# A fourth lane for the next tile's input norm and pooled sums, and a first attention lane that opens with the pooled product

**Profile.** How to read it: one execution, slowest core, us unless ns; L and a number is a source line. 1 busy time by engine, 2 the same in 40 slices (tenths; PEclk the granted TensorE clock), 3 DMA queues, 4 the chain that set the end, 5 groups by cost and what they waited for, 6 DMA issues and landing times.

```text
span 1563.4 us, 41469 instructions
## 1 busy us (share of the span) xinstructions
PE 1411.4 (90%) x16706; PEld 1172.8 (75%) x16706; DVE 966.3 (62%) x3696; ACT 742.5 (47%) x2134; POOL 385.1 (25%) x616
## 2 busy tenths in 40 slices
PE   5688998989999898999989899998989999898946
PEld 3467796868869696886969688796968779695835
DVE  5655757666575766656575765657576665755533
ACT  1254535546453554645354464645445454534421
POOL 2031405032140503223050412305041230503010
PEclk8799999999999999999999999999999999997977
DMA  9400101010010101001010100101010000000000
GB/s 278 160 32 1 33 4 33 2 35 3 5 33 5 32 2 34 3 4 33 4 33 1 35 3 5 33 4 33 1 35 2 11 26 5 3 5 1 2 5 5
DMA packets 29126, 38.44 MB, mean 25 GB/s; under 512 B 12926, under 2 KB 23080, under 8 KB 28936
## 3 DMA queue, kind: packets, MB, share of 16 engines
q1 hardware_dynamic: 28936, 35.80, 7.4%
HBM read 33.69 MB, written 2.10 MB: 23 GB/s over the span
## 4 chain that ended last, share of the span: by engine, by line
PE 65%; DVE 16%; ACT 13%; issue 4%; POOL 1%; DMA 1%; SPq 1%; POOLq 0%; DVEq 0%
PE psx L531 28%; PE psx L748 5%; PE psx L948 5%; PE psx L884 5%; PE psx L816 3%; PE psx L695 3%; PE psx L754 2%; PE psx L742 2%; PE psx L623 2%; ACT LB L1057 2%; ACT LA L988 2%; PE psx L576 2%; DVE LA L1244 1%; PE psx L733 1%; ACT mask L1036 1%
## 5 line engine op out<-in xcount | busy, mean ns | idle before, releaser
L1057 ACT ACTIVATE LB<-LB,stat_b 128x257 f32<-128x257 f32 x256 | 128.5, 504 | 110.1 <-DVE stat_b L1355 109.1
L1355 DVE CUSTOM_DVE_ANT_0 LB<-mask,psx 128x257 f32<-128x257 f32 x256 | 104.8, 420 | 70.1 <-PE psx L748 69.6
L748 PE MATMUL psx<-LB 128*128 128x257 f32 x512 | 140.0, 396 | 1.3 <-DVE XN_b L1372 1.0
L419 POOL TENSOR_TENSOR ve_c<-ve_c,mhalf 128x1 f32<-128x1 f32 x32 | 17.3, 539 | 475.8 <-DVE ve_c L1225 475.8
L531 PE MATMUL psx<-KR,LB 128*128 128x64 f32 x1024 | 130.2, 270 | 0.8 <-DVE XN_b L1372 0.7
L531 PEld LDWEIGHTS psx<-KR,LB 128*128 128x128 f32 x1024 | 124.9, 192 | 2.0 <-issue 0.7
L884 PEld LDWEIGHTS psx<-LC 32*32 32x32 f32 x7680 | 85.1, 109 | 44.9 <-issue 19.7
L884 PE MATMUL psx<-LC 32*32 32x32 f32 x7680 | 103.1, 198 | 10.2 <-DVE LC L1488 3.4
L419 POOL TENSOR_TENSOR ve_a<-ve_a,mhalf 128x1 f32<-128x1 f32 x64 | 35.2, 550 | 264.6 <-DVE ve_a L1225 263.4
L531 PE MATMUL psx<-W1m,XNT_c 128*128 128x176 f32 x512 | 100.1, 318 | 0.0
L531 PE MATMUL psx<-XNT_a,W 128*128 128x128 f32 x768 | 97.9, 278 | 1.6 <-DVE LA L1317 1.1
(11 more groups left out here) (256 smaller groups left out, 3280.6 us busy)
## 6 DMA issues: line engine op xcount, KB each, us to landing
CT<-in_ctxT SPq DMA_DIRECT2D x32, 514.0 KB, 4.5
xin<-in_x SPq DMA_DIRECT2D x16, 128.0 KB, 4.7
LB<-in_W_o SPq DMA_DIRECT2D x1, 2048.0 KB, 11.1
out<-XC SPq DMA_DIRECT2D x16, 128.0 KB, 1.7
W1m<-in_W1T SPq DMA_DIRECT2D x1, 1408.0 KB, 6.4
W2m<-in_W2T SPq DMA_DIRECT2D x1, 1408.0 KB, 10.4
W3m<-in_W3T SPq DMA_DIRECT2D x1, 1408.0 KB, 14.0
segi<-in_itok SPq DMA_DIRECT2D x64, 0.5 KB, 3.8
```

Source lines behind the costliest of these rows:

```text
L419: pool.tensor_tensor(ve[lane][:, 1:2], ve[lane][:, 0:1], mhalf[:, 0:1], ALU.pow).then_inc(s[f"ln_rstd_{lane}"], 1)
L748: mm(PB[:, q, 0:T], QT[:, b, (2 * pb + q) * P:(2 * pb + q + 1) * P], KT[:, b], start=True, stop=True).then_inc(s["s_ps"], 1)
L1057: act.activation(EX[k % 2][:, q], EX[k % 2][:, q], ACT.Exp, bias=stat["b"][:, m:m + 1], scale=-1.0, accum_out=stat["b"][:, m + 2:m + 3]).t ...
L1355: dve.tensor_tensor_reduce(EX[k % 2][:, q], mask[:, k // 2], PB[:, q, 0:T], -1.0, 3e38, ADD, ALU.min, stat["b"][:, m:m + 1]).then_inc(s["s ...
```

**Starting point.**

- median of 3 runs: 1567.48 us (1562.50 to 1571.04)
- the profiled execution: 1565.23 us, span of its trace 1563.4 us
- PE busy: 1411.4 us, 90% of the span
- PE weight loads (overlap with matmuls): 1172.8 us, 75%
- DVE busy: 966.3 us, 62%
- ScalarE (ACT) busy: 742.5 us, 47%
- GpSimd (POOL) busy: 385.1 us, 25%
- chain that ended last: PE 65%, DVE 16%, ACT 13%, issue 4%
- DMA queue of SyncE: 35.80 MB, 7.4% of 16 engines

**Task.**

```python
    x = x + _L0_xattn_ref(_layernorm(x), ctx_2048, ...)        # scan over the context, projected, averaged over time
    x = x + _L0_attn_ref(_layernorm(x), ...)                   # scores of feature by feature, softmax
    x = x + _L0_ffn_ref(_layernorm(x), ...)                    # ternary weights
    x = x + _L1_xattn_ref(_layernorm(x), ctx_2048, itok, ...)  # 16 heads on compressed keys, rope
    x = x + _L1_attn_ref(_layernorm(x), ...)                   # short convolution, gated delta rule
    x = x + _L1_ffn_ref(_layernorm(x), ...)                    # 2 of 8 experts

def _L0_xattn_ref(Z, kv, decay, W_in, b_in, W_out, b_out, gamma, beta):
    K = sigmoid(decay); x = kv @ W_in.T + b_in
    states = scan(s = K * s + x_t)
    y = Z + mean(states @ W_out.T + b_out, over time)
    return (y - mu) / sqrt(var + 1e-5) * gamma + beta
```

**Modification.** The input norm's statistics and scaling, the addition of the bias and the pooled terms leave lane a for a lane d, which uses VectorE and GpSimd alone and has no PSUM. Its stages stand between the experts and the convolution in the round, ahead of lane a's opening for the same tile. The products of the terms go to two buffers of their own in turn, and the replicated sums to one of their own. Lane a opens with `a.norm_in` (on PE the last key row and the pooled product), then the keys, in swapped banks, between the steps of the norm chain. On SyncE the loads of x, context and indices are issued separately, and the context of tile 1 ahead of the wait for the ternary weights. Whether an engine's stage of another lane comes ahead of lane a's is set by the new list.

```diff
 TURNS = """
-a.krope2 b.qT3 c.lt1 a.krope3 a.at0_0 a.at0_1 a.krope a.klrope c.lz2 b.s0 c.lt2 b.s1 b.p0 b.p0_1 c.apply0
...
-b.p6_1 c.m5 b.o5 c.m6 b.p7 b.p7_1 b.o6 c.m7 c.gT0 b.o7 c.gT1 c.gT2 c.down0 b.oT_last c.down1 b.up0 b.up1
-c.down2 c.stats0 c.scale0 a.up1 a.up1_1 a.up2 c.norm5 a.up2_1 c.qkv0 c.qkv1 c.gba a.down0 c.softplus c.decay
-a.down1 a.down2 b.stats c.conv_a b.kl b.keysT0 b.keysT1 c.decays c.conv_b b.kleftT b.scale0 b.mask c.silu
-a.keys0 c.natural a.keys1 b.normq a.scale0 c.kqT c.dts a.kleft b.qc c.unit a.norm_in b.q0 a.scale1 c.kqT_1
-b.rope0 a.stats2 a.scale2 c.gram b.q1 b.rope1 c.mask b.q2 a.norm0 a.krope0 b.rope2 a.krope1 b.q3 a.qk0 b.rope3
-a.v0 c.lz0 b.qT0 a.s0_0 c.lt0 b.qT1 c.lz1 a.s0_1 b.qT2
...
+c.m6 b.p6_1 b.o5 d.stats a.scale3 c.m7 c.gT0 b.p7 b.p7_1 b.o6 c.gT1 a.normf c.gT2 b.o7 c.down0 a.up0 a.up0_1
+b.oT_last c.down1 d.pool0 b.up0 b.up1 c.down2 a.up1 c.stats0 c.scale0 a.up1_1 a.up2 d.pool1 d.scale c.norm5
+a.up2_1 c.qkv0 c.qkv1 d.rep c.gba c.softplus a.down0 a.down1 a.down2 c.decay b.stats b.kl b.keysT0 b.keysT1
+b.kleftT c.conv_a c.decays b.scale0 b.mask c.conv_b c.silu a.norm_in a.keys0 b.normq c.natural b.qc a.scale1
+a.stats2 a.keys1 c.kqT c.dts c.unit b.q0 a.scale2 b.rope0 b.q1 b.rope1 b.q2 c.kqT_1 a.norm0 a.krope0 c.gram
+c.mask a.krope1 a.qk0 a.v0 c.lz0 b.rope2 a.s0_0 c.lt0 b.q3 b.rope3 b.qT0 c.lz1 b.qT1 a.s0_1 c.lt1 b.qT2
...
@@ buffers @@
-        prod = view(LA, 0, DC * BT, T)
-        crep = view(LA, 2100, DC, BT, S)
-        ytmp = view(LA, 2400, D)
+        prod = [sb(f"prod{k}", [P, T]) for k in range(2)]
+        crep = sb("crep", [P, DC, BT, S])
+        ytmp = XN["d"][:]
@@ SyncE @@
+            sp.wait_ge(s["keys_ps"], 2)
+            sp.wait_ge(s["pool_terms"], DC * BT)
+            load_ctx(1)
+
             sp.wait_ge(s["ternary"], 3)
...
             for t in range(TILES):
-                if t + 1 < TILES:
-                    sp.wait_ge(s["residual_ps_a"], nth(t, 0, 3))
-                    sp.wait_ge(s["pool_terms"], nth(t))
+                if 0 < t < TILES - 1:
+                    sp.wait_ge(s["residual_a"], nth(t - 1, 0, 3))
+                    load_x(t + 1)
+                if 0 < t < TILES - 1:
+                    sp.wait_ge(s["keys_ps"], nth(t, 1, 2))
+                    sp.wait_ge(s["pool_terms"], nth(t, DC * BT - 1, DC * BT))
                     load_ctx(t + 1)
@@ PE @@
             def lane_a(t):
-                if t == 0:
-                    pe.wait_ge(s["ld_ctx"], 32)
+                yield "a.norm_in"
+                pe.wait_ge(s["ld_ctx"], 32 * t + 32)
+                if t > 0:
+                    pe.wait_ge(s["ffn"], nth(t - 1, 2, 3))
+                chunks(PA[0:BT, 0, D:D + P], lambda c: CT[:, c, :, T - 1], lambda c: WK[:, c], DC)
+                pe.wait_ge(s["pooledrep"], nth(t))
+                chunks(PA[:, 0, 0:D], lambda c: crep[:, c].rearrange("p b s -> p (b s)"), lambda c: Wc[:, c],
+                       DC).then_inc(s["residual_ps_a"], 1)
                 for half in range(2):
                     yield f"a.keys{half}"
                     if half == 0:
-                        pe.wait_ge(s["ld_ctx"], 32 * t + 32)
                         if t > 0:
                             pe.wait_ge(s["residual_a"], nth(t - 1, 2, 3))
+                    else:
+                        pe.wait_ge(s["kleft"], nth(t))
...
-                yield "a.kleft"
-                ...
-                yield "a.norm_in"
-                ...
-                yield "a.norm0"
-                pe.wait_ge(s["keys_ev"], nth(t, 1, 2))
+                yield "a.norm0"
+                pe.wait_ge(s["keys_ev"], nth(t, 0, 2))
@@ VectorE @@
+            def lane_d(t):
+                u = t % 2
+                terms = DC * BT
+                yield "d.stats"
+                norm_stats(t, "d", 0, xin[u][:], ld_xin[u], 16 * (t // 2) + 16)
+                for c in range(DC):
+                    yield f"d.pool{c}"
+                    if c == 0:
+                        dve.wait_ge(s["ld_ctx"], 32 * t + 32)
+                        if t > 0:
+                            dve.wait_ge(s["pooledrep"], nth(t - 1))
+                    for b in range(BT):
+                        k = c * BT + b
+                        if k > 1:
+                            dve.wait_ge(s["pool_terms"], nth(t, k - 2, terms))
+                        dve.tensor_tensor_reduce(prod[k % 2][:], CT[:, c, b], coef[:], 1.0, 0.0, MUL, ADD,
+                                                 pooled[:, k:k + 1]).then_inc(s["pool_terms"], 1)
+                yield "d.scale"
+                if t > 0:
+                    dve.wait_ge(s["residual_a"], nth(t - 1, 0, 3))
+                norm_scale(t, "d", 0, xin[u][:])
+                dve.wait_ge(s["ln_x_d"], nth(t))
+                dve.tensor_tensor(ytmp, XN["d"][:], biasrep[:], ADD).then_inc(s["ysum"], 1)
+                yield "d.rep"
+                dve.wait_ge(s["pool_terms"], nth(t, terms - 1, terms))
+                if t > 0:
+                    dve.wait_ge(s["residual_ps_a"], nth(t - 1, 0, 3))
+                dve.tensor_copy(crep[:].rearrange("p c b s -> p (c b) s"),
+                                pooled[:].unsqueeze(2).to_broadcast([P, terms, S])).then_inc(s["pooledrep"], 1)
             def lane_a(t):
-                for c in range(DC):
-                    yield f"a.keys{c}"          # norm_stats(xin), 8 tensor_tensor_reduce, crep
-                ...
-                yield "a.scale0"
-                norm_scale(t, "a", 0, xin[u][:])
+                yield "a.norm_in"
                 dve.tensor_tensor(xbeta, xin[u][:], beta[:], ADD).then_inc(s["xbeta"], 1)
-                dve.wait_ge(s["ln_x_a"], nth(t, 0, 4))
-                dve.tensor_tensor(ytmp, XN["a"][:], biasrep[:], ADD).then_inc(s["ysum"], 1)
```

More of the change, by code:

```diff
@@ L34 @@
 TURNS = """
-a.krope2 b.qT3 c.lt1 a.krope3 a.at0_0 a.at0_1 a.krope a.klrope c.lz2 b.s0 c.lt2 b.s1 b.p0 b.p0_1 c.apply0
-a.s0_2 c.apply1 b.s2 b.p1 a.s0_3 b.p1_1 c.apply2 b.o0 c.apply3 c.onorm b.s3 a.at0_2 b.p2 b.p2_1 c.onorm_scale
-b.o1 a.at0_3 c.oT b.s4 c.out b.p3 b.p3_1 b.o2 a.av0 c.scale1 c.norm6 b.s5 b.p4 b.p4_1 c.route c.route_probs
-c.m0 a.av0_T b.o3 c.m1 a.av0_out b.s6 c.m2 a.scale3 c.m3 c.m4 b.p5 b.p5_1 a.normf b.o4 a.up0 b.s7 a.up0_1 b.p6
-b.p6_1 c.m5 b.o5 c.m6 b.p7 b.p7_1 b.o6 c.m7 c.gT0 b.o7 c.gT1 c.gT2 c.down0 b.oT_last c.down1 b.up0 b.up1
-c.down2 c.stats0 c.scale0 a.up1 a.up1_1 a.up2 c.norm5 a.up2_1 c.qkv0 c.qkv1 c.gba a.down0 c.softplus c.decay
-a.down1 a.down2 b.stats c.conv_a b.kl b.keysT0 b.keysT1 c.decays c.conv_b b.kleftT b.scale0 b.mask c.silu
-a.keys0 c.natural a.keys1 b.normq a.scale0 c.kqT c.dts a.kleft b.qc c.unit a.norm_in b.q0 a.scale1 c.kqT_1
-b.rope0 a.stats2 a.scale2 c.gram b.q1 b.rope1 c.mask b.q2 a.norm0 a.krope0 b.rope2 a.krope1 b.q3 a.qk0 b.rope3
-a.v0 c.lz0 b.qT0 a.s0_0 c.lt0 b.qT1 c.lz1 a.s0_1 b.qT2
+b.p2_1 c.onorm_scale b.o1 a.at0_3 c.oT b.s4 b.p3 b.p3_1 b.o2 c.out a.av0 b.s5 b.p4 c.scale1 a.av0_T b.p4_1
+b.o3 a.av0_out c.norm6 b.s6 c.route c.route_probs b.p5 c.m0 b.p5_1 c.m1 c.m2 c.m3 c.m4 b.o4 c.m5 b.s7 b.p6
+c.m6 b.p6_1 b.o5 d.stats a.scale3 c.m7 c.gT0 b.p7 b.p7_1 b.o6 c.gT1 a.normf c.gT2 b.o7 c.down0 a.up0 a.up0_1
[4 more added lines that the diff above has]
+c.mask a.krope1 a.qk0 a.v0 c.lz0 b.rope2 a.s0_0 c.lt0 b.q3 b.rope3 b.qT0 c.lz1 b.qT1 a.s0_1 c.lt1 b.qT2
+a.krope2 c.lz2 b.qT3 a.krope3 a.at0_0 c.lt2 a.at0_1 b.s0 c.apply0 b.s1 a.krope b.p0 b.p0_1 b.s2 a.klrope
+c.apply1 a.s0_2 b.p1 b.p1_1 c.apply2 b.o0 c.apply3 a.s0_3 a.at0_2 c.onorm b.s3 b.p2
 """.split()
@@ L106 @@
 ld_const ld_x0 ld_xk ld_xs prep_pool ld_f0 ld_a0 ld_xw ld_s ld_m ld_ctx prep_ps prep_act prep_dve prep_done ternary
-ln_stats_a ln_stats_b ln_stats_c ln_mv_a ln_mv_b ln_mv_c ln_var_a ln_var_b ln_var_c ln_rstd_a ln_rstd_b ln_rstd_c
-ln_x_a ln_x_b ln_x_c lnT_ps_a lnT_ps_b lnT_ps_c lnT_a lnT_b lnT_c residual_ps_a residual_ps_b residual_ps_c
+ln_stats_a ln_stats_b ln_stats_c ln_var_a ln_var_b ln_var_c ln_rstd_a ln_rstd_b ln_rstd_c
+ln_x_a ln_x_b ln_x_c ln_stats_d ln_var_d ln_rstd_d ln_x_d lnT_ps_a lnT_ps_b lnT_ps_c lnT_a lnT_b lnT_c residual_ps_a residual_ps_b residual_ps_c
 residual_a residual_b residual_c
@@ L117 @@
 """.split()
-FIRST = {"a": "a.keys0", "b": "b.stats", "c": "c.stats0"}
+FIRST = {"d": "d.stats", "a": "a.norm_in", "b": "b.stats", "c": "c.stats0"}
 def order_of(turns):
@@ L195, in view @@
             return v
-        LANES = "abc"
+        LANES = "abcd"
         st = {n: sb(f"st_{n}", [P, 6]) for n in LANES}
@@ L201, in perceiver_kernel @@
         ve = {n: sb(f"ve_{n}", [P, 2]) for n in LANES}
-        stat = {n: sb(f"stat_{n}", [P, 64]) for n in LANES}
+        stat = {n: sb(f"stat_{n}", [P, 64]) for n in "abc"}
         XN = {n: sb(f"XN_{n}", [P, D]) for n in LANES}
-        XNT = {n: sb(f"XNT_{n}", [P, DC, P]) for n in LANES}
+        XNT = {n: sb(f"XNT_{n}", [P, DC, P]) for n in "abc"}
         XA = sb("XA", [P, D])
@@ L315, in nth @@
             return n * t + k + 1
-        LNS = {"a": 4, "b": 1, "c": 2}
```

(79 more changed lines are left out.)

**After the run.** Change in run time: -4.8%.

The kernel after takes 1491.51 us (median of 4 runs, 1491.08 to 1491.79); the kernel before, beside it, took 1566.68 us. The ratio is 0.952, with a 95% interval of 0.9493 to 0.9546: 75 us faster, where 35 us were forecast and the range ended at 1508 us.

The account below looks back on a forecast made before the run. The prediction took lane a's opening as bound by chains through VectorE and the rest of the round by TensorE. Waits of 27 and 13 us won, less 10, give 30; with 5 at the start, 1567.5 - 30 - 5 is 1532 us, range 1508 to 1558.

Parts of the forecast that it names:

- the opening of each round was bound by chains through VectorE, and the rest by TensorE: Around lane a's opening, 4.8 us of TensorE's 20.5 us idle behind VectorE chains; TensorE busy 69.65 of the next 70 us.
- VectorE's moved work is free in its new place: Norm statistics, pooled sums, scaling and replication move where VectorE has some 30 us to spare a round, off the path.
- The matmul work stays the same, so only idle time can be won: On TensorE: the change leaves matmul work as it was, so the forecast counts gains from idle time only.
- the wait for lane c's activation: Largest TensorE idle, 38.5 us in 16 times, ahead of lane c's transposition; 70%, 27 us, to go through filling work.
- the wait for lane a's norm: Second TensorE idle, 25.6 us; half, 13 us, to go by an earlier chain start and half the keys as cover.
- The wait ahead of lane c's gram matrices: Third TensorE idle, 14.2 us behind lane c's gram copy; to stay, since that chain is not shortened by itself.
- The 10 us to be given back for lane c's chain: Loss of 10 us, because lane c's chain from activation to masks has to fit into the shorter opening.
- the early context load: At the start, tile 1's context loads ahead of the large weights, saving about 5 us of the keys' wait.
- The way to the other side: Lane c's chain starts later and ends last each round: 0.8 us in each of 16 rounds, 1580 us; chance of slower 0.06.

**Why the direction was right and the size was not.**

The main cause of the 75 us is the new order on TensorE in lane a's opening: the pooled product first, half of the keys behind it, and only then the transposition that waits for lane c's activation. Putting the product alone behind half of the keys, that transposition and the query compression took the kernel from 1491.5 to 1566.9 us, all of the gain. Putting only that half of the keys behind the transposition took it to 1546.1 us, so both places count and their losses don't add up. With the new order in the opening and the old list elsewhere the kernel took 1499.2 us. Lane d (the next tile's norm and sums, taken out of the opening) is the condition and by itself the smaller part: with lane d and the old order it took 1544.5 us, and with lane d's work back in the opening under the new order 1625.0 us. In single rounds the steps are 90.2 to 90.6 us before, 88.6 with lane d at full clock (90.0 and more where the clock fell), 85.9 with the new opening and 85.4 with the rest of the new list. How much of the 75 us the new order would bring at half clock was not measured.

The prediction was faster, 1532 us, with a range of 1508 to 1558; the direction held and the range did not.

- That the opening of each round was bound by chains through VectorE, and the rest by TensorE, was right. The opening went from 19.85 to 14.75 us and the rest stayed at 70.7 us. Eight added matmuls in the old opening changed nothing (1571.1 us, ratio 1.0009): TensorE then waited 0.92 us for the replicated sums. VectorE freed of that work, in the old order, shortened a round by 1.8 us where the clock stayed at full.
- That VectorE's moved work is free in its new place was right: the rest of the round has 3.9 us more of it at the same length.
- "The matmul work stays the same, so only idle time can be won" is the step that failed. TensorE's idle time fell by 39.3 us, near the 35 forecast, and its busy time, put at nothing, by 34.1 us with the same 16706 matmuls. By the estimate from the mean granted clocks (0.951 and 0.966) the clock makes up at most 26 us of the 34, and the rest stays open. Before, the granted clock was 0.50 behind the wait of 2.2 us for lane c's activation; after, the wait is 1.3 us and the clock stays at 1.00 through the opening. The granted clock of 0.92 in the opening, against 1.00 in the rest, stood among the rows ahead of the prediction and was not used.
- What the clock is worth depends on what else binds. In the kernel before, full clock by eight added matmuls a tile brought nothing. With VectorE freed and the old order, rounds at full clock took 88.6 to 88.8 us and rounds in which it fell 90.0 to 91.3; added matmuls brought 3 us in all (1544.5 to 1541.7), as only 5 of 14 rounds had lost it. With the new order and the product put later, rounds took 87.9 to 88.2 us at full clock and mostly 91.9 to 92.8 behind the fall, and added matmuls brought 37 us (1566.9 to 1529.6); the later start of the norm chain is the other 38. The Trainium skill, in "TensorE: Matmul & The Clock Gate", section "HAM oscillation — how this bites in real kernels", advises for thin matmuls with a wait in each pass of the loop to restructure the loop so that TensorE stays warm. The traces agree that the clock is lost and won round by round: the second half of the keys took 3.02 us before and 1.95 us after. In the kernel before, though, winning it back brought no time, as VectorE's chain ended last there.
- The single waits were mis-sized. Of the wait for lane c's activation 27 us were to go and 14.9 went (38.5 to 23.6). Of the wait for lane a's norm 13 us were to go and 15.2 went. The wait ahead of lane c's gram matrices, 14.2 us, was to stay and fell to 1.8 us, as other work now stands between; a new one of 6.9 us, for lane c's scaled keys, came in. A wait for GpSimd ahead of lane c's decay product, 13.2 us, was not in the sum and fell to 4.4.
- The 10 us to be given back for lane c's chain did not show as such: a round is 5.0 us shorter, against 2 in the forecast (30 us in 15 rounds). Nearest to it are the new wait of 6.9 us and the end of the program, 2.6 us longer.
- At the start, 5 us were forecast for the early context load and 5.9 us came. That is not the load alone: with the same early load and the old order, tile 1's norm was transposed only 2.2 us earlier than before.
- The way to the other side, lane c's chain starting later and ending last, did not come: that transposition starts 7.3 us behind the down projection, where it was 7.1, and what stands ahead of it only fills a wait that was there. With the first keys taken out of that place the kernel took 1546.1 us, 55 us more, with a wait of 3.05 us and in most rounds the half clock behind it.

**What to carry to other kernels.**

Where a stretch has two chains that both leave TensorE waiting, issue first the short product that starts one of them, and let bulk work without dependents (here the keys) fill the other's wait; and make that product's operand ahead of the stretch, as here the order without that cost more than it brought (1625.0 us). Read the granted clock of each stretch as a term of the sum: matmuls at half clock are counted as busy and look like work that can't be saved. Whether full clock is worth anything shows when a few matmuls whose result is overwritten are put into the wait: a gain says that the chain runs through TensorE. No change can say that another engine sets the pace, or that the clock had mostly stayed up; single rounds with and without the fall, side by side in one trace, tell these apart.

**What the runs showed of the hardware.**

- Adding work made a kernel faster: eight more matmuls for each of 16 tiles (256 more in the trace, which counts each twice) took it from 1566.9 to 1529.6 us. The wait of 2.86 us became 1.08, and the clock behind it no longer fell to half.
- The same wait did not always cost the clock. With lane d alone TensorE waited 2.23 us for the activation in every round, and the clock fell in 5 of 14; with the product put later it waited 2.86 us, and the clock fell in 12 of 14. Runs of one and the same kernel differ by it, from 1538.1 us at a mean clock of 0.966 to 1548.0 at 0.958, and from 1559.7 at 0.943 to 1571.9 at 0.935. With lane d alone it was at 1.00 in one stretch of 200 us and at 0.97 in another:

```profile
600.00:800.00 200.00, 185.83 (x2395) 153.64 (x2396) 130.51 (x502) 102.24 (x294) 64.60 (x101) 1.00 0.07 20
1000.00:1200.00 200.00, 190.77 (x2218) 162.97 (x2217) 129.50 (x514) 99.70 (x291) 48.49 (x77) 0.97 0.05 15
```

- How long it stays at half differs as well: between 3 and 4 us behind the 2.2 us wait before, and some 9 us behind the 2.86 us wait with the product later. What decides either was not looked into.
